# Attention with the values stationary, probabilities divided before they are turned, and norm vectors applied in the ScalarE copies

**Profiler page.** How to read it: one execution, slowest core, us unless ns; L and a number is a source line. 1 busy time by engine, 2 the same in 40 slices (tenths; PEclk the granted TensorE clock), 3 DMA queues, 4 the chain that set the end, 5 groups by cost and what they waited for, 6 DMA issues and landing times. The chain is left out here.

```text
span 908.4 us, 14710 instructions
## 1 busy us (share of the span) xinstructions
PE 692.0 (76%) x4182; PEld 568.0 (63%) x4183; DVE 568.9 (63%) x1554; ACT 296.0 (33%) x513; POOL 313.7 (35%) x442
## 2 busy tenths in 40 slices
PE   4529952555555347999999998049999999999993
PEld 3414541222222226888888887049999999999992
DVE  4789988899999647787777762823333343333331
ACT  5675652576677623333333331000000000000000
POOL 5110000476667722221122101313444444444431
PEclk9958965555666559999999997569999999999997
DMA  6413205000000010000000001946666666666644
GB/s 217 129 21 50 48 10 178 30 1 1 0 0 1 0 49 1 13 24 24 13 23 25 18 18 41 311 169 190 181 191 179 174 174 179 181 190 188 184 118 109
DMA packets 62844, 83.01 MB, mean 91 GB/s; under 512 B 25945, under 2 KB 49705, under 8 KB 62601
## 3 DMA queue, kind: packets, MB, share of 16 engines
q1 hardware_dynamic: 52566, 65.89, 22.8%
q0 software_dynamic: 8448, 13.91, 7.8%
q10 hardware_dynamic: 1779, 2.60, 0.9%
HBM read 71.03 MB, written 13.46 MB: 93 GB/s over the span
## 5 line engine op out<-in xcount | busy, mean ns | idle before, releaser
L1917 PEld LDWEIGHTS banks<-arena,early 128*128 128x128 f32 x1248 | 147.0, 194 | 4.4 <-issue 2.5
L1917 PE MATMUL banks<-arena,early 128*128 128x128 f32 x1248 | 147.4, 277 | 1.9 <-DVE arena L1951 1.3
L1929 PE MATMUL banks<-late,arena 128*128 x624 | 141.2, 379 | 0.9 <-DVE arena L1959 0.9
L1929 PEld LDWEIGHTS banks<-late,arena 128*128 128x128 f32 x624 | 115.5, 190 | 15.4 <-issue 1.3
L1951 DVE TENSOR_TENSOR arena<-banks,arena 128x1024 f32<-128x1024 f32 x39 | 47.8, 1225 | 113.4 <-PE banks L1917 113.4
L1891 ACT ACTIVATE arena<-banks 128x256 f32<-128x256 f32 x39 | 15.0, 384 | 289.6 <-PE banks L1907 289.6
L1879 POOL DMA_INDIRECT sum_dram<-arena x39 | 62.1, 1591 | 27.9 <-POOL arena L1877 27.9
L1959 DVE TENSOR_TENSOR arena<-banks,keep 128x256 f32<-128x256 f32 x39 | 16.6, 425 | 70.1 <-PE banks L1929 70.1
L1870 POOL DMA_INDIRECT arena<-y_dram,arena x39 | 49.2, 1261 | 27.8 <-POOL arena L1868 27.8
L1285 POOL TENSOR_SCALAR keep<-keep 128x1 f32<-128x1 f32 x16 | 3.5, 218 | 130.3 <-DVE keep L1540 109.1
L1381 PE MATMUL banks<-late,arena 128*128 128x384 f32 x128 | 47.0, 512 | 1.2 <-DVE arena L1519 0.6
(11 more groups left out here) (294 smaller groups left out, 1408.7 us busy)
## 6 DMA issues: line engine op xcount, KB each, us to landing
early<-in_L_ffn_W_dram SPq DMA_DIRECT2D x39, 1024.0 KB, 6.6
late<-in_L_ffn_W_dram SPq DMA_DIRECT2D x8, 1024.0 KB, 11.9
sum_dram<-keep SPq DMA_DIRECT2D x17, 128.0 KB
keep<-in_x_dram SPq DMA_DIRECT2D x4, 512.0 KB, 10.3
arena<-in_L_ffn_w_dram POOLq DMA_DIRECT2D x2, 1024.0 KB, 7.2
y_dram<-keep SPq DMA_DIRECT2D x16, 128.0 KB, 1.7
out_dram<-sum_dram SPq DMA_DIRECT2D x4, 512.0 KB, 5.9
keep<-in_L_ffn_b_dram SPq DMA_DIRECT2D x1, 1024.0 KB, 4.8
```

Of the source, the lines that this page charges most:

```text
L1917: mm = pe.matmul(h_ps[:, j, :], w1[p][:, k, j * P:(j + 1) * P], xT[:, k * P:(k + 1) * P], start=(k == 0), stop=(k == KD - 1))
L1929: mm = pe.matmul(m.bank(5)[:, 0, 0:D], hT[p][:, k * P:(k + 1) * P], w2[:, bass.ds(of[2], 1), k, :].rearrange("p e d -> p (e d)"), start=(k ...
```

**Starting point.**

| | before |
|---|---|
| time, median of 3 | 909.66 us (909.41 to 912.61) |
| profiled execution: time, span | 910.13 us, 908.4 us |
| busy share of the span: PE, PEld, DVE, ACT, POOL | 76%, 63%, 63%, 33%, 35% |
| mean granted TensorE clock | 0.843 |
| waits of PE from 330 to 580 us, longest group | 7.7 us, once, for the first normalized x |

**Computes.**

```python
q = layernorm(layernorm(x, vid_g, vid_b) @ Wq, q_g, q_b)      # 256 -> 768
k = layernorm(kv_in @ Wk, k_g, k_b)                           # 77 keys for each batch entry
v = kv_in @ Wv
q, k, v = (split(q) * scale, split(k), split(v))              # 12 heads of 64
sim = jnp.einsum('bhid,bhjd->bhij', q, k)
attn = jax.nn.softmax(sim, axis=-1)
out = jnp.einsum('bhij,bhjd->bhid', attn, v)
return out @ Wo + bo
...
x = x + jnp.tanh(g_xattn[1]) * xattn(layernorm(x), ctx_1024)
```

**Change tried.** The value product has its operands swapped: the values of a head are stationary and the turned probabilities move, so that o comes out turned. Even heads write the PSUM partitions 0 to 63, odd heads 64 to 127. The turn of o goes. The division moves ahead of the turn of the probabilities, as a sum, a reciprocal and a product on VectorE. The scale and bias of the two layer norms (of x and of q) are no longer applied by VectorE along the free dimension but by ScalarE, per partition, in the copies of the turned tiles, in pieces of 128 columns; the normalizations on VectorE become one pass each. The steps change their order on PE, ACT and DVE, and the program of PE is unrolled whole.

```diff
-            for dst, src in ((m.qg, a["L1_xattn_q_g"]), (m.qb, a["L1_xattn_q_b"]), (m.vg, a["L1_xattn_vid_g"]),
-                             (m.vb, a["L1_xattn_vid_b"]), (m.bo, a["L1_xattn_bo"])):
-                sp.dma_start(dst, bcast(src, P)).then_inc(m.ld_attn, 16)
+                             (m.vb, a["L1_xattn_vid_b"])):
+                sp.dma_start(dst, src.rearrange("(k p) -> p k", p=P), allow_slow_non_contiguous=True)\
+                  .then_inc(m.ld_attn, 16)
+            sp.dma_start(m.bo, bcast(a["L1_xattn_bo"], P)).then_inc(m.ld_attn, 16)
...
             def copy_x(t, p):
                 wait(q["xT"], t + 1)
                 wait(q["q"], t)
-                act.activation(hT, m.bank(6)[:, 0, 0:D], ACT.Copy).then_inc(q["hT"], 1)
+                for k in range(KD):
+                    cp = act.activation(hT[:, k * P:(k + 1) * P], m.bank(6)[:, 0, k * P:(k + 1) * P], ACT.Identity,
+                                        bias=m.vb[:, k:k + 1], scale=m.vg[:, k:k + 1])
+                cp.then_inc(q["hT"], 1)
 
             def copy_q(t, p):
                 wait(q["qT"], t + 1)
                 wait(q["S"], t - 1)
-                act.activation(halves(qT[p]), t_ps, ACT.Copy).then_inc(q["qTc"], 1)
+                for i in range(PAIRS):
+                    cp = act.activation(qT[p][:, i * P:(i + 1) * P], t_ps[:, i // 3, i % 3 * P:(i % 3 + 1) * P],
+                                        ACT.Identity, bias=m.qb[:, i:i + 1], scale=m.qg[:, i:i + 1])
+                cp.then_inc(q["qTc"], 1)
...
             def copy_o(t, p):
-                wait(q["oT"], t + 1)
+                wait(q["PV"], t * 2 + 2)
                 wait(q["out"], t - 1)
                 act.activation(halves(oT[p]), t_ps, ACT.Copy).then_inc(q["oTc"], 1)
...
-            pipeline(act, [(copy_x, 2), (copy_q, 3), (copy_y, 7), (copy_p(0), 4), (copy_o, 5), (copy_p(1), 4),
-                           (exponent, 3)], TILES, HEAD)
+            pipeline(act, [(copy_x, 2), (copy_q, 3), (copy_y, 7), (copy_p(0), 4), (copy_p(1), 4), (exponent, 3),
+                           (copy_o, 4)], TILES, HEAD)
...
             def turn_p(n):
                 def stage(t, p):
-                    wait(q["exp"], t + 1)
+                    wait(q["pn"], t + 1)
...
-            def turn_o(t, p):
-                wait(q["o"], t * 2 + 2)
-                wait(q["qTc"], cap(t + 3))
-                for i in range(PAIRS):
-                    mm = pe.transpose(t_ps[:, i // 3, i % 3 * P:(i % 3 + 1) * P], o[p][:, i * P:(i + 1) * P],
-                                      m.ident)
-                mm.then_inc(q["oT"], 1)
...
             def values(n):
                 def stage(t, p):
                     b = (t - p) // 2
                     wait(q["PTc"], t * 2 + n + 1)
-                    wait(q["qg"], cap(t + 3))
-                    if n:
-                        wait(q["o1"], t)
-                        wait(q["lg"], t - 2)
+                    wait(q["qTc"], cap(t + 2))
+                    wait(q["oTc"], t)
                     for i in range(6):
-                        mm = pe.matmul(pv_ps[n][:, i, :], pT[:, 6 * n + i, :],
-                                       m.v[:, bass.ds(b, 1), 6 * n + i, :].rearrange("s b e -> s (b e)"),
-                                       start=True, stop=True)
+                        mm = pe.matmul(t_ps[i % 2 * DH:(i % 2 + 1) * DH, n, i // 2 * P:(i // 2 + 1) * P],
+                                       m.v[:, bass.ds(b, 1), 6 * n + i, 0:DH].rearrange("s b e -> s (b e)"),
+                                       pT[:, 6 * n + i, :], start=True, stop=True)
                     mm.then_inc(q["PV"], 1)
                 return stage
 
-            pipeline(pe, [(turn_y, 7), (turn_x, 2), (turn_q, 3), (query, 2), (turn_p(0), 4), (turn_o, 5), (scores, 3),
-                          (turn_p(1), 4), (logits, 7), (output, 5), (values(0), 4), (values(1), 4)],
-                     TILES, HEAD)
+            pipeline(pe, [(turn_y, 7), (turn_x, 2), (query, 2), (turn_q, 3), (turn_p(0), 4), (scores, 3), (turn_p(1), 4),
+                          (logits, 7), (output, 5), (values(0), 4), (values(1), 4)],
+                     TILES, TILES)
...
             def norm(t, p):
                 wait(q["r"], t + 1)
                 wait(q["xT"], t)
-                dve.scalar_tensor_tensor(h, work(t), mv[p][:, 0:1], m.vg, ALU.subtract, ALU.mult)\
-                   .then_inc(q["t1"], 1)
-                wait(q["t1"], t + 1)
-                dve.scalar_tensor_tensor(h, h, r[p], m.vb, ALU.mult, ALU.add).then_inc(q["h"], 1)
+                dve.tensor_scalar(h, work(t), mv[p][:, 0:1], r[p], ALU.subtract, ALU.mult).then_inc(q["h"], 1)
...
             def query_norm(t, p):
                 wait(q["rq"], t + 1)
-                wait(q["qg"], t + 1)
-                dve.scalar_tensor_tensor(qn[p], qn[p], rq[p], m.qb, ALU.mult, ALU.add).then_inc(q["qn"], 1)
+                wait(q["qT"], t - 1)
+                dve.tensor_scalar(halves(qn[p]), q_ps, mvq[p][:, 0:1], rq[p], ALU.subtract, ALU.mult)\
+                   .then_inc(q["qn"], 1)
...
-            def average(t, p):
-
-                for n in range(2):
-                    wait(q["PV"], t * 2 + n + 1)
-                    wait(q["o"], t * 2 + n - 1)
-                    dve.reciprocal(rden[:, 6 * n:6 * n + 6], pv_ps[n][:, :, DH]).then_inc(q["rden"], 1)
-                    wait(q["rden"], t * 2 + n + 1)
-                    wait(q["oT"], t - 1)
-                    dve.tensor_tensor(o[p].rearrange("p (n h e) -> p n h e", n=2, e=DH)[:, n],
-                                      pv_ps[n][:, :, 0:DH],
-                                      rden[:, 6 * n:6 * n + 6].unsqueeze(2).to_broadcast([P, 6, DH]),
-                                      ALU.mult).then_inc(q["o"], 1)
+            def divide(t, p):
+
+                rows = prob[p].rearrange("p (h s) -> p h s", s=S)
+                wait(q["exp"], t + 1)
+                wait(q["rden"], t)
+                dve.tensor_reduce(total, rows, AX.X, ALU.add).then_inc(q["total"], 1)
+                wait(q["total"], t + 1)
+                wait(q["pn"], t)
+                dve.reciprocal(rden, total).then_inc(q["rden"], 1)
+                wait(q["rden"], t + 1)
+                dve.tensor_tensor(rows, rows, rden.unsqueeze(2).to_broadcast([P, HEADS, S]), ALU.mult)\
+                   .then_inc(q["pn"], 1)
...
-            pipeline(dve, [(stats, 0), (norm_y, 6), (norm, 1), (query_stats, 2), (shift, 3), (query_norm, 2),
-                           (add_out, 5), (keep_logits, 7), (average, 4), (add_x, 5), (stats_y, 5)], TILES, HEAD)
+            pipeline(dve, [(divide, 4), (stats, 0), (norm_y, 6), (query_stats, 2), (norm, 1), (query_norm, 2), (shift, 3),
+                           (add_out, 5), (keep_logits, 7), (add_x, 5), (stats_y, 5)], TILES, HEAD)
```

More of the change, by code:

```diff
@@ L106, in allocate @@
     m.keys_end = m.late.at
[L107 to L110, removed]
+    m.qg = m.late.take(P, PAIRS)
+    m.qb = m.late.take(P, PAIRS)
+    m.vg = m.late.take(P, KD)
+    m.vb = m.late.take(P, KD)
     m.bo = m.late.take(P, D)
@@ L1172, in attention @@
     h, hT = arena.take(P, D), arena.take(P, D)
-    qn, qT, prob, o, oT = pair(INNER), pair(INNER), pair(HEADS * S), pair(INNER), pair(INNER)
+    qn, qT, prob, oT = pair(INNER), pair(INNER), pair(HEADS * S), pair(INNER)
     pT = arena.take(S, HEADS * P).rearrange("s (h j) -> s h j", h=HEADS)
@@ L1189, in attention @@
     m.y_dram = nc.dram_tensor("y_dram", [TILES * P, D], F32, kind="Internal").ap()
-    stq, mvq, rq, top, rden = pair(12), pair(2), pair(1), arena.take(P, HEADS), arena.take(P, HEADS)
+    stq, mvq, rq = pair(12), pair(2), pair(1)
+    top, total, rden = (arena.take(P, HEADS) for _ in range(3))
     wq = m.wa.rearrange("p (k n) -> p k n", k=KD)
@@ L1194, in attention @@
     HEAD = 10
-    names = ("st mv v r t1 h xT hT k0 q stq mvq vq rq qg qn qT qTc kb S top sub exp PT PTc PV rden o oT oTc out o1 x3 "
+    names = ("st mv v r h xT hT k0 q stq mvq vq rq qn qT qTc kb S top sub exp total rden pn PT PTc PV oTc out o1 x3 "
              "qscale ldg sty mvy vy ry y yp yT G lg st_x").split()
@@ L1210, in attention @@
     p_ps = m.bank(6, 2)[:, :, 0:HALF]
-    PVW = DH + 1
-    pv_ps = [m.bank(3)[:, 0, 0:6 * PVW].rearrange("p (h e) -> p h e", h=6),
-             m.bank(2)[:, 0, 0:6 * PVW].rearrange("p (h e) -> p h e", h=6)]
     def work(t):
@@ L1296, in _ @@
             wait = Waits(act, sem("tick_act"))
+            act.wait_ge(q["qscale"], 2)
             def copy_x(t, p):
@@ L1365, in logits @@
                 wait(q["yT"], t + 1)
-                wait(q["qg"], cap(t + 6))
-                wait(q["o"], cap(t + 3) * 2)
+                wait(q["qn"], cap(t + 6))
                 wait(q["lg"], t)
@@ L1375, in query @@
                 wait(q["hT"], t + 1)
-                if isinstance(t, int):
-                    wait(q["qg"], t)
-                wait(q["o"], t * 2 - 4)
+                wait(q["qn"], t)
```

(13 more changed lines are left out.)

**Effect.** New time over old: 1.0567, so slower.

The changed kernel takes 962.43 us (median of 4, 961.62 to 964.74) against 911.13 us before in the same comparison: 1.0567 times as long (95% interval 1.0536 to 1.0599), 51 us more.

What follows compares the result with a forecast made beforehand. It took TensorE, busy for a whole 20 us window, to set the pace. Per turn +1.0 +1.0 -0.66 -0.65 gave +0.7, over 16 tiles +11 us, less some 3 while filling: 918 us, 903 to 932 in 8 of 10 cases.

Steps and rivals of the forecast that it cites:

- The query product waits 1.0 us for the copy of x: TensorE, attention stage: query starts about 1.5 us after the values, short turns fill 0.4, so +1.0 us per turn.
- The turn of the first probabilities covers a part of the copies of q: TensorE ahead of the scores: only this transposition covers the split copies of q, leaving a wait of 1.0 us per turn.
- Six copies of 128 columns take 1.2 to 1.7 us: ScalarE, copy of turned q split in six: one piece 0.28 us, from the durations of two earlier copies.
- The value product: half of a possible gain, 0.65 us: TensorE: 2.63 us of values could halve if even and odd heads run together; half the gain counted, -0.65 us per turn.
- The turn of o: 0.66 us less, and VectorE keeps slack: TensorE loses the transposition of o, -0.66 us per turn; VectorE swaps passes of about equal length and keeps slack.
- Some 3 us back while the pipeline fills: Pipeline filling, before the steady turns: shorter vector passes give back some 3 us, with no profile row shown.
- Per turn the forecast was +0.7 us: One round of the attention pipeline: +1.0 +1.0 -0.66 -0.65, so +0.7 us, over 16 tiles +11 us.

**Why the prediction was wrong.**

It had the direction and no more: 918 us and at most 932 were forecast, 962 came. The main cause of the loss is the new order on TensorE, the query product ahead of the turn of q. With that one line put back, and all else of the change kept, the kernel takes 915.2 us in place of 962.4. Put alone into the kernel before, that order costs 27 us (911.3 to 938.2).

- **The query product waits 1.0 us for the copy of x, which stands behind the copy of o.** Right in the mechanism, and in size partly by luck: 1.02 us in the turn that was read. The copy of x, now in two pieces, took 0.80 us where 0.39 was counted, but the turns of y and x ahead of it filled 0.65 us and not 0.4, and the copies followed each other without the gaps that were allowed for.
- **The turn of the first probabilities covers a part of the copies of q, and 1.0 us of waiting is left ahead of the scores.** This is the step that failed. The turn of the probabilities covers nothing, because it waits itself: it writes the PSUM bank that holds the turned y, and so waits for the copy of y, which ScalarE does after the copies of q. In the kernel before, that same wait was there and cost almost nothing (2.1 us in all), since 2.7 us of query product lay between. I had read only the waits that the change adds or edits, not an unchanged one whose cover the reordering took away. The wait is 2.84 us. With the copy of y moved ahead of the copies of q, the probabilities start at once, 1.71 us of waiting is left ahead of the scores, and the time is 932.2 us in place of 962.4.
- **Six copies of 128 columns take 1.2 to 1.7 us.** They take 2.20. I had drawn a line through two plain copies (0.39 us for 256 columns, 0.80 for 768), but the new ones also read a scale and a bias per partition: one takes 459 ns (median), where the line gives about 290. The Trainium skill's page "ScalarE: Activation LUTs", section "What ACT_TABLE_LOAD costs", adds about 93 ns for each such operand and lets neighbours overlap by as much; by its figures six would take an estimated 2.4 us, and the trace agrees within a tenth with its 2.20. No run changes the operands alone. The length matters only where it is exposed: with one plain copy of q in place of the six, and the new order kept, the kernel takes 931.6 us, and with the six copies under the query product, in the old order, 915.2.
- **What the prediction did not hold at all: the clock.** In 11 of 12 turns, behind some 2.8 us of idleness, TensorE turns the first probabilities at 0.50 of its clock, 1.2 in place of 2.4 GHz, and forms the scores at 0.63 in the mean, so they take 1.33 us in place of 0.68 and 2.46 in place of 1.58: 1.5 us per turn. Three small products put into the wait, which ended no later, kept the clock at 1.00 and took the time from 962.4 to 944.9 us. Behind a wait of 1.45 us (one plain copy of q) and one of 1.71 us (the copy of y moved ahead) the clock held; it also held in one turn behind 2.77 us, so the length of the wait alone does not tell. The loss is no sum of parts: the order alone costs 27 us, all else alone 4, both 51.
- **The value product: half of a possible gain, 0.65 us.** Too little: 2.63 fell to 1.47 us, almost the half that two output halves working at once would give. The Trainium skill's page "TensorEngine Tiling (Array Packing)", section "Theoretical Speedup", gives up to twofold where a dimension, here the stationary columns, is at most 64; the trace shows 1.8. Whether the halves did work at once is not shown: the swap also halved the columns of each weight load (24 loads show 1.29 us, where they showed 2.86), and no run separates the two.
- **The turn of o: 0.66 us less, and VectorE keeps slack.** Right: no long wait of TensorE in the steady turns ends on the division.
- **Some 3 us back while the pipeline fills.** Not in the end: the first turn of x does come 2.4 us earlier (331.0 in place of 333.5 us), but the first turn of y 12.0 us later. In between, three query products, which take 2.7 us at the full clock, take 5.3, 4.7 and 4.3 us to the next step, at 0.50, 0.56 and 0.62 of it, and the copies are waited for as in the steady turns. The old order returns 8.2 us; in the other 3.8, too, two query products run at about half of the clock. No run separates these terms.

Per turn the forecast was +0.7 us, and the turn that was read grew by 3.5 (from 13.54 us; against the 13.00 of most turns before, by 4). The 2.8 between them are the longer wait (+1.8), the clock (+1.5) and the shorter value product (-0.5).

The gain in work was real, 1.8 us per turn on TensorE. With the old order put back it still came to only 2.2 us between the first and the last turn of y, because TensorE waits there in each turn for the copy of o, at the probabilities and at the logits: it is no longer the engine that is always full.

**What to carry to other kernels.**

When a change reorders the steps of the engine that sets the pace, go through every wait of each moved step and of the step behind it, unchanged ones too, and ask what work covered that wait before; who shares its buffer, and what stands ahead of that in the other engine's queue, sets its new length. A copy costs little while it is covered and up to its whole length when it is not, so price its length only after its place. A wait on TensorE can also slow the work behind it: look at the granted clock there, and count both.

**What the runs showed of the hardware.**

Adding 2 us of useless matmuls per turn made a kernel 17.5 us faster, by keeping the clock at 1.00 through a stretch that ended no earlier. In the changed kernel the clock fell behind 11 of 12 waits of 2.76 to 2.84 us; behind waits of 1.45 and 1.71 us in two of its variants it held. A ScalarE copy of 128 columns with scale and bias per partition took 459 ns, 367 each in a row of six, so one plain copy of 768 columns in 0.81 us was 2.7 times as fast. Float32 matmuls with 64 stationary columns, alternating between output partitions 0 to 63 and 64 to 127, took 1.47 us for 24, against 2.63 with 128 stationary columns and 65 moving ones; what part the alternation has in it, no run separates.
